# An audio tower on one core: the small products of its recurrent network moved over 32 columns in place of 16

**Trace summary.** One profiled execution on the slowest core, in us unless ns is written; L12 is line 12 of the kernel. 1 busy time (PEld: TensorE's weight loads), 2 busy tenths in 40 slices (PEclk: granted clock), 3 DMA queues, 4 the chain that ended last, 5 costly groups with the idle time before them and its releaser, 6 DMA issues. The chain is left out here.

```text
span 6429.7 us, 110711 instructions
## 1 busy us (share of the span) xinstructions
PE 5366.4 (83%) x33113; PEld 3132.1 (49%) x33113; DVE 5017.1 (78%) x13605; ACT 2447.0 (38%) x5722; POOL 916.9 (14%) x902
## 2 busy tenths in 40 slices
PE   2465663576669999999999999999999888877868
PEld 1122233454534444444444444444444588866757
DVE  8698998998678888888888888888888554466643
ACT  3323210001235555554554555545555322233333
POOL 2000000364021111111111111111121000002000
PEclk6688885688679999999999999999999755588979
DMA  0000000000011211212112221121211000000000
GB/s 7 2 0 0 0 4 15 3 4 3 4 51 47 56 43 45 64 46 56 43 43 57 55 56 43 43 56 45 61 49 43 22 4 4 5 4 6 0 12 6
DMA packets 193613, 177.96 MB, mean 28 GB/s; under 512 B 36770, under 2 KB 187236, under 8 KB 192740
## 3 DMA queue, kind: packets, MB, share of 16 engines
q1 hardware_dynamic: 188516, 170.40, 9.8%
q0 software_dynamic: 4608, 1.48, 0.3%
HBM read 146.71 MB, written 25.09 MB: 27 GB/s over the span
## 5 line engine op out<-in xcount | busy, mean ns | idle before, releaser
L1710 PE MATMUL me_kv<-me_weight,me_table 128*128 128x484 f32 x4096 | 2076.5, 589 | 0.0
L1981 DVE SCALAR_TENSOR_TENSOR me_weight<-me_d_bank,me_raw 128x484 f32<-128x484 f32 x2048 | 1344.8, 657 | 435.4 <-PE me_d_bank L1701 182.8
L1881 ACT ACTIVATE me_raw<-me_e_bank 128x484 f32<-128x484 f32 x2048 | 1172.5, 573 | 1176.9 <-PE me_e_bank L1693 1153.5
L1710 PEld LDWEIGHTS me_kv<-me_weight,me_table 128*128 128x128 f32 x4096 | 705.2, 190 | 232.0 <-ACT me_kvT L1914 42.0
L1693 PE MATMUL me_e_bank<-me_mov_e,me_pick_e 120*128 120x484 bf16 x2048 | 760.5, 371 | 26.3 <-DMA me_mov_e<-me_seconds 11.1
L1701 PE MATMUL me_d_bank<-me_mov_d,me_pick_d 128*128 128x484 bf16 x2048 | 757.0, 370 | 0.4 <-DVE me_weight L1981 0.3
L1701 PEld LDWEIGHTS me_d_bank<-me_mov_d,me_pick_d 128*128 128x128 bf16 x2048 | 202.9, 99 | 636.8 <-issue 482.9
L1693 PEld LDWEIGHTS me_e_bank<-me_mov_e,me_pick_e 120*128 120x128 bf16 x2048 | 199.5, 97 | 476.7 <-issue 388.1
L2258 PE MATMUL rc_sum<-rc_a,rc_w 128*128 128x16 bf16 x11568 | 356.0, 174 | 52.6 <-issue 41.0
L1664 POOL TENSOR_TENSOR me_shift<-me_lowest,me_log_total 121x4 f32<-121x4 f32 x64 | 13.7, 214 | 2598.3 <-ACT me_log_total L1903 2598.3
L2258 PEld LDWEIGHTS rc_sum<-rc_a,rc_w 128*128 128x128 bf16 x11568 | 346.2, 103 | 72.4 <-issue 49.6
(11 more groups left out here) (646 smaller groups left out, 9107.4 us busy)
## 6 DMA issues: line engine op xcount, KB each, us to landing
me_mov_e<-me_firsts SPq DMA_DIRECT2D x512, 181.5 KB
me_mov_e<-me_seconds SPq DMA_DIRECT2D x512, 45.4 KB
me_table<-in_memory SPq DMA_DIRECT2D x32, 512.0 KB, 3.9
me_firsts<-me_staged SPq DMA_DIRECT2D x192, 60.5 KB
me_seconds<-me_staged SPq DMA_DIRECT2D x192, 60.5 KB
gw_src_rows<-src_table,gw_src_at POOLq DMA_INDIRECT x144, 2.4
gt_dst_i<-in_L_ffn_edge_index SPq DMA_DIRECT2D x1, 1024.0 KB, 4.9
gt_src_i<-in_L_ffn_edge_index SPq DMA_DIRECT2D x1, 1024.0 KB, 7.2
```

The costliest lines, as they stand in the source:

```text
L1710: ins = nc.tensor.matmul(kv[:, b % 2, 0:TK], table[:, c, :], weight[:, c % 4, :], start=(c == 0), stop=(c == CHUNKS - 1))
L1881: nc.scalar.activation(raw[:, c % 4, :], e_bank[:, c % 2, 0:TK], ACT.Exp).then_inc(exped, 1)
L1981: nc.vector.scalar_tensor_tensor(out=weight[:, c % 4, :], in0=d_bank[:, c % 2, 0:TK], scalar=15.5, in1=raw[:, c % 4, :], op0=ALU.is_le, op ...
```

**Starting point.**

- time, median of 3 runs (lowest to highest): 6418.97 us (6412.07 to 6420.37)
- time of the profiled execution: 6431.52 us
- its span: 6429.7 us
- mean granted TensorE clock over the span: 0.866
- TensorE busy: 5366.4 us (83%)
- VectorE busy: 5017.1 us (78%)
- ScalarE busy: 2447.0 us (38%)
- products of the recurrent steps (L2258): 11568, first at 5101.9 us, last at 5594.3 us

**Computes.**

```python
def _rnn_layer(inp, W_ih, W_hh, b_ih, b_hh):
    pre = jnp.einsum('bsi,hi->bsh', inp, W_ih) + (b_ih + b_hh)
    h0 = jnp.zeros((inp.shape[0], W_hh.shape[0]), dtype=inp.dtype)

    def step(h, p_t):
        h = jnp.tanh(p_t + h @ W_hh.T)
        return (h, h)
    _, hs = jax.lax.scan(step, h0, jnp.swapaxes(pre, 0, 1))
    return jnp.swapaxes(hs, 0, 1)
h = _rnn_layer(x, W_ih_0, W_hh_0, b_ih_0, b_hh_0)
h = _rnn_layer(h, W_ih_1, W_hh_1, b_ih_1, b_hh_1)
return h @ fc_w.T + fc_b
```

**Modification.** The PSUM banks of the stage become one tensor, of which the old three are parts. Columns 352 to 511 of each bank, behind the two blocks of 176, were not used. Each recurrent product now has 32 columns: its state part is read twice by a broadcast, once for the 16 columns of its step and once for columns 352 to 367 of the same bank, which nobody reads. The weights, the number of products and all waits stay.

```diff
-        sum0, sum1 = s.ps("sum0", [P, 2, BANK]), s.ps("sum1", [P, 2, BANK])
-        final = s.ps("final", [TP, 4, BANK])
+        every = s.ps("every", [P, 8, BANK])
+        sum0, sum1, final = every[:, 0:2], every[:, 2:4], every[0:TP, 4:8]
+        SPARE = KC * S * B
...
                     for m in range(KC):
+                        at = BANK * bank + S * B * m + B * t
+                        apart = SPARE - S * B * m - B * t
+                        both = every[:].rearrange("p q n -> p (q n)")[:, at:at + 2 * apart] \
+                            .rearrange("p (two n) -> p two n", two=2)[:, :, 0:B]
                         for k in range(KC):
                             for w_part in range(PARTS - part):
-                                ins = nc.tensor.matmul(columns(bank, m, t), w[:, w_part, k, P * m:P * m + P],
-                                                       parts[:, part, k], start=False, stop=(part == PARTS - 1),
+                                ins = nc.tensor.matmul(both, w[:, w_part, k, P * m:P * m + P],
+                                                       parts[:, part, k].unsqueeze(1).to_broadcast([P, 2, B]),
+                                                       start=False, stop=(part == PARTS - 1),
                                                        skip_group_check=True)
...
-                        step(sum0[:, buf], w0, t, a0[:, (S * buf + t + 1) % 2], S * c + t, lead0, tanh0,
+                        step(buf, w0, t, a0[:, (S * buf + t + 1) % 2], S * c + t, lead0, tanh0,
...
-                            step(sum1[:, 1 - buf], w1, t, a1[:, (S * (1 - buf) + t + 1) % 2], S * (c - 1) + t,
+                            step(3 - buf, w1, t, a1[:, (S * (1 - buf) + t + 1) % 2], S * (c - 1) + t,
```

**Forecast.** It took the rounds as bound by waits in turn on products, tanh and subtractions, and the input batches by the clock. From 6419 us, 29 us less gave 6390 us, range 6365 to 6424.

**Outcome.** The edit hardly moved the run time (-0.33%).

The changed kernel took 6405.78 us (median of 18 runs, 6387.39 to 6424.33), the kernel before 6426.43 us (18 runs, 6412.07 to 6444.01). The ratio is 0.9967, with a 95% interval of 0.9959 to 0.9976: faster by 15 to 26 us. The profiled execution of the changed kernel took 6410.15 us; its span is 6408.4 us with a mean granted clock of 0.890 (before: 6429.7 us and 0.866).

The account below looks back on a forecast made before the run.

Parts of the forecast that it names:

- the 29 us that I took: Recurrent stage: expected saving from faster input products between the rounds, with a clock that still falls at times.
- I expect no gain in the rounds: Rounds of two steps: waiting in turn on products, two tanh and three subtractions, they gain nothing from a faster clock.
- at a fully high clock all input batches would halve, 46 us less: Input products of both layers between the rounds: 92 us over 22 chunks, tied to the clock, 46 us less.
- about 6 of these 46 us were had already: Input batches: clock 0.57 in place of 0.50 means about 6 us already gained, leaving about 40.
- The cut from 40 to 29 us: Input batches: saving lowered from about 40 to 29 us because the clock still falls at times.
- The price: Products of the rounds: 32 columns take 26.7 ns at 1.2 GHz against a 25 ns pace, hidden at 2.4 GHz.
- a clock that stays low: Slower side, in the rounds: every product 1.7 ns longer, 20 us in all, 6439 us; 0.12 for slower by over 0.2%.

Follow-up runs that it names:

- a second pair: The changed kernel profiled once more against the merged banks with 16 columns, on the same chip; 6406.97 us, ratio to before 0.9965.

**Why the prediction was right, and which terms were off.**

I predicted 6390 us, with a range of 6365 to 6424, and 0.68 for faster; 6405.78 us was measured, faster by 0.33%. The direction and the reason held: a higher clock shortens the input products and leaves the rounds as they are. The size did not: 20.6 us less between the medians of 18 runs, about 70% of the 29 us that I took. Of the 15.8 us by which the forecast missed, 8.4 are this shortfall; the other 7.5 come from its starting point, the median of three runs, 6418.97, where 18 runs gave 6426.43.

**The main cause.** With 32 columns in the products of the steps, the granted clock of the recurrent stretch rose from 0.55 to 0.85, and the batches of input products for layer 1 (one batch a chunk) that found it high took 1.41 us in place of 2.73. Their sum over 22 chunks fell from 59.8 to 44.5 us: 15.3 of the 20.8 us that the stretch lost (the stretch runs from the first to the last product of the steps). The clearest proof is a pair of kernels with the loops written out: 32 in place of 16 columns took 28.2 us off the stretch; the layer 1 batches lost 27.1, those of layer 0 lost 1.8, and the rest grew by 0.7. With 32 columns only in the five rounds (a round is one step of each layer) ahead of the layer 1 batches, these summed to 46.4 us; with 32 only in the other six rounds of the chunk, to 58.8. With the banks merged and 16 columns the time was that of before, ratio 1.0001 (0.9989 to 1.0013).

The Trainium skill, "TensorE: Matmul & The Clock Gate", section "What's actually happening", says that the throttled clock is the default and that activity of the engine releases it. The trace agrees as far as the doubled columns, with the same number of products, took the clock of the stretch from 0.55 to 0.85.

**"I expect no gain in the rounds": held.** A round waits in turn on products, two tanh and three subtractions. Medians from one first tanh of layer 0 to the next, in the kernels with the loops written out, are about 1.35 us with 16 columns at mostly the low clock and about 1.34 with 32 at mostly the high one. In the kernels with loops the stretch without its batches fell by 3.7 us, and by 5.4 in a second pair, where two profiles with 16 columns differ by 3.3 from each other; with 32 columns in only a part of the rounds it rose, by 0.9 and 2.5 us. Whether a few microseconds belong to the rounds stays open.

**That at a fully high clock all input batches would halve, 46 us less: mis-sized, by layer 0.** The layer 1 batch did nearly halve, 2.73 to 1.41 us, 29 us over 22 chunks. The layer 0 batch went from 1.47 to 1.38 us only, at a granted clock of 1.00. I had put 22 times 0.74, 16 us, for it; it can give 2. Its records show that: a median of 516 ns before and 515 after. I had taken a product of 176 columns as tied to the clock because of its columns, and had not asked where its operand comes from. It reads `x` with a step of 242 elements from one column to the next, where layer 1 reads neighbours, and it has 65 rows where layer 1 has 128. Which of these holds it was not tried. The loop's changing addresses do not: written out, with 32 columns, the batch took 1.37 us too.

**That about 6 of these 46 us were had already, since the clock before was 0.57 and not 0.50: wrong.** The clock of 0.57 was no sign of batches at the high level. Before, all 22 layer 1 batches took 2.61 to 2.73 us: the clock rose behind a batch, when the rounds were already running again, and those gain nothing from it. The window of a layer 1 batch in the kernel before, at clock 0.50, comes right ahead of one at 1.00 (5158 to 5160) in which the rounds run:

```profile
5156.00:5158.00 2.00, 2.00 (x10) 1.72 (x9) 0.32 (x3) 0.00 (x0) 0.00 (x0) 0.50 0.00 0
```

**The cut from 40 to 29 us, for a clock that still falls at times: taken without a cause.** In the changed kernel ten layer 1 batches stayed at 2.73 us. Eight of them are the first batch behind a turn of TensorE's loop, where the engine is idle for about 4 us; in a second profile of the same kernel all eight behind a turn were slow again. One such gap in the changed kernel, TensorE in windows of two microseconds, then the batch:

```profile
5400.00:5402.00 2.00, 1.90 (x67) 1.00 0.04 8
5402.00:5404.00 2.00, 0.00 (x0) 0.82 0.05 8
5404.00:5406.00 2.00, 0.10 (x4) 0.50 0.00 0
5406.00:5408.00 2.00, 2.00 (x30) 0.50 0.03 8
```

The clock falls from 1.00 to 0.50 while the engine stands idle for 4.00 us; then come one step and a batch of 2.73 us. The other two slow batches do not stand behind a turn: the first of the stage, slow in every kernel here, and one in the middle, for which no run shows a cause. With the loops written out there are no such gaps, 20 of 22 batches took 1.41 or 1.42 us, and the sum fell to 33.4 us. I did not count that idle time, although it stands in the kernel before, one step ahead of the batch that I measured at 5406.53:

```profile
5405.88 0.79 PE L2258 MATMUL rc_sum<-rc_a,rc_w 128*128 128x16 bf16 x24 [4.15 <-issue]
```

The Trainium skill, "TensorE: Matmul & The Clock Gate", section "HAM oscillation — how this bites in real kernels", tells of bursts that each start at the low clock because a wait came ahead. The trace agrees: all eight batches behind a turn took 2.73 us, and eleven of the other fourteen 1.41 or 1.42.

**Luck.** These errors offset each other in part. Layer 0 made the 46 us too large by 15; the 6 us "had already" were taken off wrongly; the slow batches cost 14 us where I took off 11; and 4 us came in rounds and gaps, where I expected none. That the sum of 29 us came as near as it did to 21 owes something to chance.

**The price: smaller than I feared, and in another place.** For a clock that stays low I put 1.7 ns more on every product of the steps, 20 us in all. Where one layer runs alone at the end, at clock 0.50 in both kernels, starts of the first tanh of a step show it, before and after:

```profile
5591.85 0.20 ACT L2315 ACTIVATE rc_a<-rc_sum 128x32 bf16<-128x32 f32 x1 [1.03 <-PE rc_sum L2258]
...
5593.20 0.20 ACT L2315 ACTIVATE rc_a<-rc_sum 128x32 bf16<-128x32 f32 x1 [1.03 <-PE rc_sum L2258]
```

```profile
5581.35 0.20 ACT L2321 ACTIVATE rc_a<-rc_every 128x32 bf16<-128x32 f32 x1 [1.04 <-PE rc_every L2263]
...
5582.71 0.20 ACT L2321 ACTIVATE rc_a<-rc_every 128x32 bf16<-128x32 f32 x1 [1.04 <-PE rc_every L2263]
```

A step of 24 products took 1.36 in place of 1.35 us: about 0.01 us a step, where 24 times 1.7 ns would have been 0.04. The 1.7 ns came from the pace of the fullest window, 25 ns a product; over five and a half rounds before it was 31 ns (264 products in 8.17 us).

**What to carry to other kernels.**

In this kernel columns that nobody reads paid, since TensorE was full of tiny products, was listed as busy and still had a low granted clock. They paid only as much as the wide products behind them gain from the clock, so time those one by one at both levels before counting on a halving. Look at the clock of the batch itself and not at the mean of the stage, and look for an idle gap right ahead of it, as at the turn of this loop, behind which all eight batches ran at the low level.

**What the runs showed that I had not expected.**

Writing the loops out gained more than the gaps. With the loops of TensorE, ScalarE and VectorE written out, and 16 columns, the kernel was 1.2% faster (0.9884), and the stretch fell by 60 us, from 492.5 to 432.4. Before, the eight gaps over 2 us, counted from the start of one product to the start of the next, sum to 31.5 us. The idle time that the steps' products and weight loads together spent waiting for nothing that the profile shows (a gap counts for both), before and then written out with 16 columns (us, times):

```profile
  issue: 90.6, 92
```

```profile
  issue: 11.9, 38
```

The rounds got shorter too: five and a half of them, 264 products, go from 8.17 us (5419.44 to 5427.61, before) to 7.34 us (5305.07 to 5312.41, written out, 16 columns), and the median time from one step of layer 0 to the next falls from 1.45 to 1.57 us at most steps of the chunk to about 1.35. Whether the shorter rounds come from waits on constants in place of register values, from the instruction stream, or from the order in which engines leave the turn, was not tried. The Trainium skill, "Runtime: NRT & Kernel Launch", section "Instruction fetch mechanics", says that a taken branch to a place that is no longer held makes the engine fetch that code anew before it goes on. The trace agrees as far as there are eight gaps of 3.6 to 4.3 us before and none when the loop is written out; it does not show what the engine does in them.
